# Inverse y transform with stationary constants, no row copies, and Pool's store wait moved

## The chip, the cores and the metric

One core of a Trainium2 chip. The metric is the device time of one execution in microseconds (us), median of three runs. Engines: TensorE (PE), VectorE (DVE), ScalarE (ACT), GpSimd (Pool), SyncE (SP), and 16 DMA engines that SP's and Pool's queues share. All data are float32.

## The reference

The input is `x` (8, 64, 192, 192): batch, channel, height y, width x. For each batch element:

```python
h = group_norm(x, gn1)                       # 8 groups of 8 channels
xf = rfft2(h, axes=(y, x), norm='ortho')     # only modes [:32, :32] are kept
o1 = gelu(complex 16x16 block products with w1, + b1)
o2 = complex block products with w2, + b2
h = irfft2(o2 padded with zeros) + h + x     # spectral layer, two residuals
residual = h
feats = gelu(fe_w @ group_norm(h, gn2) + fe_b)          # 1x1 convolution
shared = mean over 2 of gelu(shared_w[s] @ feats + b)
gate = top-4 softmax of a small network on mean(feats)  # 16 experts
out = shared + sum over the 4 chosen of gate_e * gelu(expert_w[e] @ feats + b) + residual
```

The 2D transforms over 192 points are matrix products with constant cosine and sine tables, since only 32 x 32 modes are kept.

## The kernel before

The kernel has two stages, each a loop over the 8 batch elements.

**Spectral stage.** For each batch element x is loaded in 8 tiles of 8 channels (SP, L342, four slots). PE transforms each tile along y (`f1`, L422), ACT copies the result out (L622), PE turns it (`turn`, L432), ACT copies again (L630). DVE sums the squares of each tile (`squares`, L798). In `modes(b)` PE transforms along x (L453), ACT copies the modes out (L641), PE transposes (L464), DVE copies them (L820) and works out the variance of the first normalisation (L831). Pool raises it to the power -0.5 (L733) and DVE goes on with it (L833 to L839). Two products with `w1` and `w2` follow (PE L479 and L484, ACT L647, DVE L843), a transpose (PE L496, ACT L650 into `st_modes`), and the statistics of the second normalisation (DVE L848 to L873, Pool's second power L735). Between the steps of batch b the tiles of batch b+1 are worked on: each `tile(q)` call stands at a fixed place of the engine's program, so the order is written out by hand. Engines are tied by semaphores only.

Last in `modes(b)` is the inverse transform along y (PE L521): 8 groups g, each of four matmuls of 384 columns. The stationary operand is a piece of the modes (64 rows by 64 channels), the moving one the constants `iy`. PSUM then holds channels in partitions and, along the row, real and imaginary parts times 192 y. ACT copies each group to the staging buffer `g_st` in `g_all` (L661, 128x768) with a stride over modes. Groups use two pairs of PSUM banks in turn; group g waits for the copy of group g-2.

After the power L735, Pool stores the result to the DRAM scratch `g_scratch` (`store_g`, L322): two halves, each waits for four groups and issues 8 stores of 192 KB. At the foot of its loop Pool waits until all 16 have landed (`s_gst`), and then signals `s_gfree`, for which ACT waits before it writes the staging buffer of the next batch. The next turn of the loop begins with L733. The last batch element is staged in `g_last`, at the end of `big_h`, and stored by SP.

**Expert stage.** Rows of g are loaded back with modes in partitions (`load_g`, L356, `g_all` as mode, channel, y). x is loaded a second time with channels in partitions. The image is worked on in 24 units of 2 rows in each quarter. For each unit Pool copies a piece of `g_all` to `g_row` (L751), so that 64 channels of one y stand side by side; PE uses that as the stationary operand of the inverse transform along x (`srows`, L543); DVE adds it to x (L917). PE and ACT form the features (L554, L681). 54 blocks per batch element follow, 18 shared and 36 of experts: PE L579, ACT's gelu L690 to one of three `y_buf`, DVE's add L935 into `big_h`. The add of a last expert block of a step of 1024 columns lets SP store that step (L369) and, when this has landed, load the same columns of the next batch element (L351); its first unit stands five blocks behind that add.

The power L759 and L761 of the gate are Pool's too, after the copies of the batch element.

## Time and profile before

| | |
|---|---|
| runs (three) | 1822.68, 1824.56, 1827.53 us; median 1824.56 |
| profiled execution | 1820.26 us, span 1818.4 |
| busy, share of the span | PE 85%, DVE 83%, ACT 72%, Pool 24% |
| DMA | 282.2 MB, mean 155 GB/s |
| granted TensorE clock, mean | 0.968 |
| adds L935 | 288 of experts, mean 2392 ns; 144 shared, mean 2298 ns |
| Pool copies L751 | 192, mean 1528 ns |
| stores L322 on Pool | 112 of 192 KB, median 8.5 us from issue to landing |

The span is the time from the first instruction to the last; the execution's own time is 1.9 us longer. A share is an average over both stages: the spectral stage ends at about 498 us, the expert stage fills the rest. A chain row names what the end of the program had to wait for, one piece after the other; a bracket in a timeline row is the time that the engine sat idle before the instruction, and what released it.

### The profile page before, as it was taken

How to read it: one execution, taken by the hardware profiler on the slowest of the kernel's cores; microseconds unless marked ns; L12 is line 12 of the kernel's file. 1: busy time of each engine (PE TensorE's matmuls, PEld its weight loads, DVE VectorE, ACT ScalarE, POOL GpSimd, SP SyncE). 2: the span in 40 equal slices, each digit the busy share in tenths (PEclk: the TensorE clock that was granted, in tenths of full speed). 3: DMA queues.
4: the chain of work that ended last, by engine and by line, in shares of the span. 5: the costliest groups of instructions: out<-in, count | busy, mean ns of one | idle time of the engine just before them, and what ended most of it. 6: DMA issues, size and time to landing. Idle time of an engine off the chain costs nothing.

```text
span 1818.4 us, 39699 instructions
## 1 busy us (share of the span) xinstructions
PE 1548.8 (85%) x15696; PEld 607.7 (33%) x15696; DVE 1510.8 (83%) x1662; ACT 1301.7 (72%) x1479; POOL 436.4 (24%) x367
## 2 busy tenths in 40 slices
PE   4889898898577899899889988988998898889885
PEld 2444444444232233233323323332332333233211
DVE  3566655666357999999999999999999999999998
ACT  2454444545256888888888888888888888788786
POOL 2022022221122133233223322322331331233100
PEclk8999999999899999999999999999999999999998
DMA  9998799875980776377377637636763773677034
GB/s 215 220 235 214 196 247 245 232 202 139 211 193 4 169 176 145 74 180 171 70 161 177 153 73 181 163 77 155 176 161 73 167 176 77 141 184 166 4 94 116
DMA packets 100569, 282.20 MB, mean 155 GB/s; under 512 B 22488, under 2 KB 22816, under 8 KB 98384
## 3 DMA queue, kind: packets, MB, share of 16 engines
q1 hardware_dynamic: 92192, 256.06, 60.3%
q0 software_dynamic: 8240, 24.20, 4.7%
q8 instruction: 99, 1.62, 0.4%
q14 instruction: 38, 0.31, 0.1%
HBM read 179.56 MB, written 100.66 MB: 154 GB/s over the span
## 4 chain that ended last, share of the span: by engine, by line
DVE 28%; issue 15%; DMA 15%; PE 9%; ACT 6%; SPq 1%; POOL 1%; DVEq 0%; ACTq 0%; POOLq 0%
DVE big_h L935 24%; DMA big_h<-x 8%; DMA out<-big_h 7%; PE ps L579 5%; ACT y_buf L690 5%; DVE big_h L917 2%; PE ps L543 2%; PE ps L554 1%; POOL gt L759 1%; ACT big_f L681 1%; SPq L351 1%; SPq L369 1%; PE ps L521 0%; DVE cmp_b L961 0%; DVE cmp_a L962 0%
## 5 line engine op out<-in xcount | busy, mean ns | idle before, releaser
L935 DVE SCALAR_TENSOR_TENSOR big_h<-y_buf,gate,big_h 128x2048 f32<-128x2048 f32 x288 | 688.8, 2392 | 17.4 <-DVE big_h L935 0.5
L690 ACT ACTIVATE y_buf<-ps,w_sel 128x1024 f32<-128x1024 f32 x576 | 612.3, 1110 | 68.7 <-DVE big_h L935 48.0
L579 PE MATMUL ps<-big_f,w_sel 64*64 64x512 f32 x4608 | 587.7, 605 | 60.6 <-ACT y_buf L690 58.2
L751 POOL COPY g_row<-g_all 128x256 f32<-128x256 f32 x192 | 292.9, 1528 | 689.3 <-PE ps L543 562.6
L690 ACT ACTIVATE y_buf<-ps,w_cols 128x1024 f32<-128x1024 f32 x288 | 309.2, 1111 | 71.7 <-DVE big_h L935 45.5
L579 PE MATMUL ps<-big_f,w_sh 64*64 64x512 f32 x2304 | 310.1, 635 | 57.6 <-ACT y_buf L690 56.5
L935 DVE SCALAR_TENSOR_TENSOR big_h<-y_buf,big_h 128x2048 f32<-128x2048 f32 x144 | 330.9, 2298 | 11.7 <-ACT y_buf L690 5.8
L579 PEld LDWEIGHTS ps<-big_f,w_sel 64*64 64x64 f32 x4608 | 151.2, 132 | 457.1 <-ACT y_buf L690 321.4
L917 DVE SCALAR_TENSOR_TENSOR big_h<-big_h,gt,ps 128x768 f32<-128x768 f32 x192 | 193.1, 1006 | 45.6 <-PE ps L543 31.7
L681 ACT ACTIVATE big_f<-ps,gt 128x1024 f32<-128x1024 f32 x144 | 160.5, 1115 | 77.4 <-PE ps L554 76.8
L798 DVE CUSTOM_DVE_ANT_0 big_h<-big_h 128x576 f32<-128x576 f32 x256 | 177.9, 754 | 42.5 <-DMA big_h<-x 37.6
L543 PE MATMUL ps<-c_ix,g_row 64*64 64x192 f32 x3072 | 166.3, 328 | 38.5 <-DVE big_h L917 36.3
L422 PE MATMUL ps<-big_h,c_by 64*64 64x384 f32 x1536 | 148.3, 519 | 28.3 <-DMA big_h<-x 28.3
L543 PEld LDWEIGHTS ps<-c_ix,g_row 64*64 64x64 f32 x3072 | 115.0, 132 | 167.7 <-POOL g_row L751 86.6
L579 PEld LDWEIGHTS ps<-big_f,w_sh 64*64 64x64 f32 x2304 | 83.7, 137 | 231.4 <-issue 230.3
L554 PE MATMUL ps<-big_h,fe_b 64*64 64x512 f32 x1152 | 153.9, 591 | 3.4 <-ACT big_f L681 2.9
L622 ACT ACTIVATE big_f<-ps 128x768 f32<-128x768 f32 x64 | 52.0, 812 | 133.8 <-PE ps L422 133.8
L422 PEld LDWEIGHTS ps<-big_h,c_by 64*64 64x64 f32 x1536 | 58.0, 140 | 101.1 <-issue 93.6
L322 POOL DMA_DIRECT2D g_scratch<-g_all x112 | 76.6, 692 | 59.7 <-ACT g_all L661 50.9
L630 ACT ACTIVATE big_f<-ps 96x512 f32<-96x512 f32 x128 | 69.0, 588 | 21.2 <-PE ps L432 20.5
L432 PE MATMUL ps<-c_eye,big_f 128*96 128x128 f32 x512 | 71.2, 284 | 8.0 <-ACT big_f L630 8.0
L432 PEld LDWEIGHTS ps<-c_eye,big_f 128*96 128x96 f32 x512 | 55.0, 130 | 44.7 <-issue 44.5
(151 smaller groups left out, 737.6 us busy)
## 6 DMA issues: line engine op xcount, KB each, us to landing
big_h<-x SPq DMA_DIRECT2D x224, 576.0 KB, 7.4
out<-big_h SPq DMA_DIRECT2D x144, 512.0 KB, 5.4
g_all<-g_scratch SPq DMA_DIRECT2D x32, 768.0 KB, 10.8
g_scratch<-g_all POOLq DMA_DIRECT2D x112, 192.0 KB, 8.5
big_h<-x SPq DMA_DIRECT2D x48, 384.0 KB, 5.2
g_scratch<-big_h SPq DMA_DIRECT2D x16, 192.0 KB, 3.9
w_sel<-p_experts SPq DMA_DIRECT2D x32, 32.5 KB, 1.7
y_buf<-k_ws POOLq DMA_DIRECT2D x1, 512.0 KB, 11.5
```

Of the source, the lines that this page charges most:

```text
L322: eng.dma_start(g_dram[bass.ds(b, 1), h, m:m + 8].rearrange("b m c y -> (b c) m y"), source[rows, odd * 8 + half * 4:odd * 8 + half * 4 + ...
L422: i = mm(ps[to, k, 0:2 * W], con["by"][rows, r * KR:(r + 1) * KR], xt[s][rows, u, :, r, :], start=(r == 0), stop=(r == YR - 1))
L432: i = nc.tensor.transpose(ps[0:HH, 2 + xc, c * P:(c + 1) * P], t_sb[q % 2][:, c, xc * HH:(xc + 1) * HH], con["eye"][:, :])
L543: i = mm(ps[to, 4 + q, r * W:(r + 1) * W], g_row[k, u % 2, p, r, :], con["ix"][k, :], start=True, stop=True)
L554: i = mm(ps[to, 6 + p, :], fe_b[k, :], h_q[k, q, v * BANK:(v + 1) * BANK], start=True, stop=True)
L579: i = mm(ps[to, 2 * c + q, :], w[rows, :], big_f[rows, v * PAIR + p * BANK:v * PAIR + (p + 1) * BANK], start=True, stop=True)
L681: a(big_f[:, v * PAIR:(v + 1) * PAIR].rearrange("p (a n) -> p a n", a=2), ps[:, 6:8, :], ACT.Gelu, bias=gt[:, 10:11], accum_out=gf_parts[: ...
L690: a(y_buf[m % YBUFS][:, :, c, :], ps[:, 2 * c:2 * c + 2, :], ACT.Gelu, bias=bias).then_inc(s_gelu, 1)
L751: nc.gpsimd.tensor_copy(g_row[:, u % 2], g_y[:, :, u * UROW:(u + 1) * UROW]).then_inc(s_grow, 1)
L798: i = v.tensor_tensor_reduce(out=sq[q % 2][:, c, :], in0=xv, in1=xv, scale=1.0, scalar=0.0, op0=MUL, op1=ADD, accum_out=sq_cg[:, n:n + 1])
L917: stt(hv, hv, gt[:, 11:12], ps[:, 4:6, 0:UPIX], MUL, ADD).then_inc(s_h, 1)
L935: stt(hv, y_buf[m % YBUFS].rearrange("p q j n -> p q (j n)"), 0.5 if i < SBLOCKS else gate[:, k:k + 1], hv, MUL, ADD)\
```

## The change

The inverse transform along y swaps its operands: the constants `iy` (64 y values at a time) are stationary, the modes move, 512 columns at a time. There are now 3 blocks of 64 y times 2 halves of the modes, `GSTEPS` = 6 groups. PSUM holds y in partitions (real parts above, imaginary below) and modes times channels along the row. ACT copies 128x1024 without a stride. The scratch in DRAM is laid out as batch, mode, y, channel; a store moves 64 y by 16 modes by 64 channels, 12 stores of 256 KB for a batch element. `load_g` brings modes into partitions and y, channel along the row, so `srows` takes its stationary operand from `g_all` itself: `g_row`, its copies and its semaphore are gone. The mode order of the constants `ix` is adapted.

Pool issues the two stores of each group as soon as this is staged, for the last batch element too. It looks for the landing of the stores of the batch before only after the first power.

```diff
+GY = 64
+GSTEPS = H // GY * 2
+GSTORES = GSTEPS * 2 * 16
...
-    ix = np.concatenate([ix[0::2], ix[1::2]]).reshape(KR, W)
+    ix = ix.reshape(2, 8, 2, 2, W).transpose(3, 0, 2, 1, 4).reshape(KR, W)
...
-        g_dram = nc.dram_tensor("g_scratch", [B, 2, KR, C, HH], F32, kind="Internal").ap()
+        g_dram = nc.dram_tensor("g_scratch", [B, KR, H, C], F32, kind="Internal").ap()
...
-        g_all = sb("g_all", [P, C, HH])
-        g_row = sb("g_row", [P, 2, 2, UROW, C])
+        g_all = sb("g_all", [P, HH, C])
...
             def load_g(b, part):
-                c = slice(part * C // 2, (part + 1) * C // 2)
-                for h in range(2):
-                    sp.dma_start(g_all[h * KR:(h + 1) * KR, c], g_dram[bass.ds(b, 1), h, :, c].rearrange("b m c y -> (b m) c y"))\
-                      .then_inc(s_gall, 16)
+                for h, rows in enumerate(halves):
+                    y = h * HH + part * QROW
+                    sp.dma_start(g_all[rows, part * QROW:(part + 1) * QROW].rearrange("p y c -> p (y c)"),
+                                 g_dram[b, :, y:y + QROW].rearrange("m y c -> m (y c)")).then_inc(s_gall, 16)
...
-            store_g(sp, B - 1, g_last, s_glast)
-            for part in range(2):
-                sp.wait_ge(s_glast[part], 8 * 16)
+            sp.wait_ge(s_glast, GSTORES)
...
-                    sp.wait_ge(s_grow, (b + 1) * UNITS)
+                    sp.wait_ge(s_srow, OPEN + (b + 1) * UNITS)
...
-                    for u, to in enumerate(halves):
-                        for odd, r in enumerate(halves):
-                            i = mm(ps[to, 4 + 2 * (g % 2) + odd, 0:2 * H], st_v[r, u * 8 + g, :], con["iy"][r, :],
-                                   start=True, stop=True)
+                    y, n = g // 2 * GY, g % 2 * BANK
+                    for ri, to in enumerate(halves):
+                        for odd, k in enumerate(halves):
+                            i = mm(ps[to, 4 + 2 * (g % 2) + odd, :], con["iy"][k, ri * H + y:ri * H + y + GY],
+                                   st_modes[k, n:n + BANK], start=True, stop=True)
...
-                pe.wait_ge(s_grow, b * UNITS + u + 1)
+                if u == 0:
+                    pe.wait_ge(s_gall, (b + 1) * 64)
...
-                            i = mm(ps[to, 4 + q, r * W:(r + 1) * W], g_row[k, u % 2, p, r, :], con["ix"][k, :], start=True, stop=True)
+                            i = mm(ps[to, 4 + q, r * W:(r + 1) * W], g_all[k, p * QROW + u * UROW + r, :], con["ix"][k, :], start=True, stop=True)
...
-                    a((g_st if tiles else g_last)[:, g::8].rearrange("p n r y -> p n (r y)"), ps[:, bank:bank + 2, 0:2 * H], ACT.Copy)\
-                        .then_inc(s_gw, 1)
+                    a((g_st if tiles else g_last)[:, g].rearrange("p (a n) -> p a n", a=2), ps[:, bank:bank + 2, :], ACT.Copy).then_inc(s_gw, 1)
...
-            def modes(b, store):
+            def modes(b, source, stored, first=False):
                 pool.wait_ge(s_var, 2 * b + 1)
                 nc.gpsimd.tensor_tensor(st[:, 6:7], st[:, 5:6], mhalf[:, 0:1], ALU.pow).then_inc(s_rstd, 1)
+                if not first:
+                    pool.wait_ge(s_gst, b * GSTORES)
+                pool.sem_inc(s_gfree, 1)
                 pool.wait_ge(s_var, 2 * b + 2)
                 nc.gpsimd.tensor_tensor(st[:, 25:26], st[:, 24:25], mhalf[:, 0:1], ALU.pow).then_inc(s_rstd, 1)
-                if store:
-                    store_g(pool, b, g_st, s_gst)
-
-            with pool.Fori(0, B - 1) as b:
-                modes(b, True)
-                for half in range(2):
-                    pool.wait_ge(s_gst[half], (b + 1) * 8 * 16)
-                pool.sem_inc(s_gfree, 1)
-            modes(B - 1, False)
-
-
-            g_y = g_all[:, :, :].rearrange("p c (a y) -> p a y c", a=2)
-
-            def rows(b, u):
-                pool.wait_ge(s_srow, OPEN + b * UNITS + u - 1)
-                nc.gpsimd.tensor_copy(g_row[:, u % 2], g_y[:, :, u * UROW:(u + 1) * UROW]).then_inc(s_grow, 1)
+                for g in range(GSTEPS):
+                    y, m = g // 2 * GY, g % 2 * 16
+                    pool.wait_ge(s_gw, OPEN + b * GSTEPS + g + 1)
+                    for ri, rows in enumerate(halves):
+                        pool.dma_start(g_dram[bass.ds(b, 1), ri * MODES + m:ri * MODES + m + 16, y:y + GY].rearrange("b m y c -> (b y) m c"),
+                                       source[rows, g].rearrange("p (m c) -> p m c", c=C)).then_inc(stored, 16)
+
+            modes(0, g_st, s_gst, first=True)
+            with pool.Fori(1, B - 1) as b:
+                modes(b, g_st, s_gst)
+            modes(B - 1, g_last, s_glast)
```

## Rows read from the trace of the kernel before

**Rows 1.** Head of the page: span and instructions.

```profile
span 1818.4 us, 39699 instructions
```

**Rows 2.** Busy us by stretch: PE, PEld, DVE, ACT, POOL; clock, DMA share, GB/s.

```profile
60.00:110.00 50.00, 45.48 (x540) 25.09 (x536) 34.40 (x110) 24.43 (x36) 1.84 (x3) 0.99 0.96 207
110.00:460.00 350.00, 305.06 (x3440) 151.45 (x3432) 213.24 (x626) 166.66 (x231) 82.19 (x123) 0.96 0.83 215
...
361.00:367.00 6.00, 3.49 (x4) 1.17 (x4) 4.38 (x14) 0.00 (x0) 0.56 (x1) 0.56 1.03 248
...
515.00:1811.00 1296.00, 1134.89 (x11056) 399.13 (x11048) 1219.46 (x817) 1083.63 (x1176) 331.24 (x199) 0.98 0.57 132
```

**Rows 3.** Timeline of ACT, L641: start, us, instruction [idle before].

```profile
72.63 1.02 ACT L641 ACTIVATE big_f<-ps 128x1024 f32<-128x1024 f32 x1 [5.96 <-PE ps L453]
...
122.64 1.02 ACT L641 ACTIVATE big_f<-ps 128x1024 f32<-128x1024 f32 x1 [4.90 <-PE ps L453]
...
459.33 1.02 ACT L641 ACTIVATE big_f<-ps 128x1024 f32<-128x1024 f32 x1 [6.20 <-PE ps L453]
```

**Rows 4.** Timeline of all engines, 350 to 375 us.

```profile
355.49 0.15 DVE L831 TENSOR_SCALAR st<-st 128x1 f32<-128x1 f32 x1
...
361.00 0.56 POOL L733 TENSOR_TENSOR st<-st,mhalf 128x1 f32<-128x1 f32 x1 [8.70 <-DMA g_scratch<-g_all]
361.59 0.16 DVE L833 TENSOR_TENSOR st<-st,w_cols 128x1 f32<-128x1 f32 x1 [5.95 <-POOL st L733]
...
363.51 3.78 PE L479 MATMUL ps<-big_f,w_w 128*128 128x512 f32 x4 [6.32 <-DVE big_f L839]
```

**Rows 5.** Timeline of PE, 83 to 87 us.

```profile
84.44 1.98 PE L479 MATMUL ps<-big_f,w_w 128*128 128x512 f32 x4 [1.05 <-DVE big_f L839]
```

**Rows 6.** Waits of the whole span: total us, times, longest.

```profile
DVE st L833 <- POOL st L733: 32.0, 8, 6.2
...
DVE st L869 <- POOL st L735: 5.3, 8, 0.7
```

**Rows 7.** Timeline of PE, 388 to 402 us and 503 to 506 us.

```profile
390.40 1.52 PE L521 MATMUL ps<-c_iy,big_f 64*64 64x384 f32 x16
...
397.01 5.37 PE L453 MATMUL ps<-big_f,c_bx 96*64 96x512 f32 x24
...
503.58 1.07 PE L554 MATMUL ps<-big_h,fe_b 64*64 64x512 f32 x8
```

**Rows 8.** DMA view of 337 to 342.5, 343 to 354 and 451 to 466 us.

```profile
q1 hardware_dynamic: 595, 1.30, 105.5%
...
g_scratch<-g_all POOLq DMA_DIRECT2D x8, 192.0 KB, 8.7
...
DMA packets 1263, 3.55 MB, mean 323 GB/s; under 512 B 247, under 2 KB 247, under 8 KB 1263
...
q0 software_dynamic: 890, 2.77, 81.8%
...
DMA packets 1005, 3.12 MB, mean 208 GB/s; under 512 B 246, under 2 KB 246, under 8 KB 1004
```

**Rows 9.** Timeline, stores: Pool's of batch 6, SP's of batch 7.

```profile
450.02 11.02 POOL L322 DMA_DIRECT2D g_scratch<-g_all  x16 [7.27 <-ACT g_all L661]
...
494.70 13.99 SPq L322 DMA_DIRECT2D g_scratch<-big_h  x16
```

**Rows 10.** Expert adds: costliest groups (busy, mean ns), and line L935 (min/median/max).

```profile
L935 DVE SCALAR_TENSOR_TENSOR big_h<-y_buf,gate,big_h 128x2048 f32<-128x2048 f32 x288 | 688.8, 2392 | 17.4 <-DVE big_h L935 0.5
...
L935 DVE SCALAR_TENSOR_TENSOR big_h<-y_buf,gate,big_h x288: 2334/2350/2556, 601.5 to 1808.9; 128x2048 f32<-128x2048 f32 x144
```

**Rows 11.** The chain in order of time: start, us, what.

```profile
655.88 2.35 DVE big_h L935
...
665.20 7.82 DMA big_h<-x
...
692.57 2.35 DVE big_h L935
```

More of the change, by code:

```diff
@@ L280, in build @@
         s_xt = [sem(f"xt_loaded{s}") for s in range(SLOTS)]
-        s_gst, s_glast = ([sem(f"{name}_stored{half}") for half in range(2)] for name in ("g", "last_g"))
+        s_gst, s_glast = sem("g_stored"), sem("last_g_stored")
         s_f1, s_t, s_tr, s_tt = sem("f1_done"), sem("t_written"), sem("t_turned"), sem("turned_written")
@@ L312, in alone @@
             eng.sem_inc(s_passed, 1)
-        def store_g(eng, b, source, stored):
-            for half in range(2):
-                eng.wait_ge(s_gw, OPEN + b * 8 + half * 4 + 4)
-                for u, rows in enumerate(halves):
-                    for odd in range(2):
-                        for h in range(2):
-                            m = odd * MODES + u * 16 + half * 8
-                            eng.dma_start(g_dram[bass.ds(b, 1), h, m:m + 8].rearrange("b m c y -> (b c) m y"),
-                                          source[rows, odd * 8 + half * 4:odd * 8 + half * 4 + 4, :, h * HH:(h + 1) * HH]
-                                          .rearrange("p n r y -> p (n r) y")).then_inc(stored[half], 16)
         @block.sync
@@ L369, in store @@
                     sp.dma_start(out_c[b, p, :, :, cols], h_q[rows, :, cols]).then_inc(s_store[n % SSEMS], 16)
-            for part in range(2):
-                sp.wait_ge(s_gst[part], (B - 1) * 8 * 16)
+            sp.wait_ge(s_gst, (B - 1) * GSTORES)
             for part in range(2):
@@ L378, in _ @@
                 load_x(0, n)
-            store_g(sp, B - 1, g_last, s_glast)
-            for part in range(2):
-                sp.wait_ge(s_glast[part], 8 * 16)
+            sp.wait_ge(s_glast, GSTORES)
             for n in range(3, STEPS):
@@ L445, in modes @@
                 pe.wait_ge(s_tt, OPEN + (b + 1) * NG)
-                pe.wait_ge(s_gw, OPEN + b * 8 - 1)
+                pe.wait_ge(s_gw, OPEN + b * GSTEPS - 1)
                 tt_k = tt.rearrange("p h (k r) c -> p h r k c", r=2)
@@ L459, in modes @@
                 pe.wait_ge(s_xk, b + 1)
-                pe.wait_ge(s_gw, OPEN + b * 8)
+                pe.wait_ge(s_gw, OPEN + b * GSTEPS)
                 to_c = con["eye"][:, :].rearrange("p (h r k) -> p r h k", h=2, r=2)
@@ L502, in modes @@
                 alone(pe)
-                for g in range(8):
+                for g in range(GSTEPS):
                     if g == 1:
@@ L580, in conv @@
                 i.then_inc(s_conv, 1)
-            pe.wait_ge(s_gw, OPEN + B * 8)
+            pe.wait_ge(s_gw, OPEN + B * GSTEPS)
             srows(0, 0)
@@ L652, in modes @@
                 if tiles:
-                    act.wait_ge(s_gfree, OPEN + b)
-                for g in range(8):
+                    act.wait_ge(s_gfree, b + 1)
+                for g in range(GSTEPS):
                     if g == 1:
@@ L724, in _ @@
             nc.gpsimd.memset(mhalf[:, :], -0.5).then_inc(s_half, 1)
-            pool.sem_inc(s_gfree, OPEN)
             pool.wait_ge(s_half, 1)
```

16 lines of the change are left out of this document (6 added, 10 removed).

## The prediction

> **What bounds the kernel now.** I read the span first [rows 1], then the stretches, then one batch of each stage. In the spectral stage (to 460 us) no engine is full: from 110 to 460 us PE is busy 305 of 350 us, DVE 213, Pool 82, the DMA engines 83% [rows 2]. So a chain of waits sets it. In the expert stage (515 to 1811 us) DVE is busy 1219 of 1296 us [rows 2]: DVE bounds it.
>
> The chain of one spectral batch shows the first cost. DVE writes the variance (L831) at 355.5, Pool takes its power (L733) only at 361.0 and DVE goes on at 361.6 [rows 4]. Pool stood in `wait_ge(s_gst)` at the foot of its loop: it waited for the landing of the stores of the batch before. DVE's wait for this first power is 32.0 us over eight batches; the same wait for the second power, where nothing stands ahead, is 5.3 us [rows 6]. So the landing costs 32.0 - 5.3 = 26.7 us. In the same gap PE goes idle for 6.3 us, and the four matmuls after it take 3.78 us [rows 4] where in batch 0, after 1.05 us idle, they take 1.98 [rows 5]; the granted clock is 0.56 of full from 361 to 367 us [rows 2], near the lower of its two levels.
>
> Both costs stand in the period of a batch. ACT's eviction L641 starts at 72.6, 122.6 and, six periods later, 459.3 us [rows 3]. The first period has no stores before it and no stall: 50.0 us. The other six take (459.3 - 122.6) / 6 = 56.1.
>
> **The change, part by part.**
>
> *Pool's wait moves behind the first power.* Pool waits for the landing after L733's power, before it frees the staging buffer for ACT. In the trace the landing was over at 361.0 [rows 4], and the first eviction into g_all comes some 20 us later, so nothing is late behind it. The second power and the stores are what is queued behind it on Pool; they come later still. If every period fell to 50.0 the gain is 6 x 6.1 = 36.7 us: about 25 us of stall, the rest clock. In the last batch the stall is 26.7 less those 25 and batch 0's nothing, about 2.4 us; its four matmuls may regain part of 1.8 us. I take 3.5.
>
> *Inverse y transform.* Eight groups of four matmuls of 384 columns become six of four matmuls of 512: 12,288 columns a batch both times. Seven groups take from 390.40 to 397.01 us, 6.6 us, with PE and ACT alternating over two pairs of banks [rows 7]. A group of 512 columns is 1.07 us on PE, where two groups of 384 are 1.52 [rows 7]; with 1.02 us for ACT's 1024 columns (L641) [rows 3], a pair takes 1.1 + 1.0 and 0.2 of handing over, 2.3 us. Five groups: two pairs and one, 5.8 us. The first group gains 0.2 us in length. Saved 0.6 us a batch, 4 us over the seven that lie on the chain. It could be 0 to 8.
>
> *No row copies.* 192 copies leave Pool. `srows` read g_all directly, the same matmuls with the same 64 stationary columns; PE waited for DVE there, not for the copy. What the copies cost is DVE's time: an add that begins while a copy runs takes 2.5 us, not 2.35. Mean less median, 2392 - 2350 ns, over 288 adds is 12.1 us [rows 10]; the 144 shared adds carry some 2 more. Some of it won't come back. After the add of step 1, 4 or 7 the tile goes out, the next tile comes in and DVE waits for it: the add ends at 658.2, the load begins at 665.2 and takes 7.8 us, the next unit starts at 673.0; this is 14.8 us of a cycle of 692.6 - 655.9 = 36.7 [rows 11]. In that 40% an earlier add only waits longer for the DMA. 14 x 0.6 = 8 us. Bounds: 4 (everything near a load lost) and 14. ACT and PE are 84% and 88% busy there [rows 2], so they don't take over for 1%.
>
> *Stores: other runs, other order.* Per batch 16 stores of 512 runs of 384 B become 12 of 1024 runs of 256 B: equal bytes, 12,288 runs for 8,192. The trace has no 256 B store. Below: equal bytes, equal time. Above: equal time per run, half as much again. Stores alone move 3.12 MB in 15 us, some 28 ns per run and engine; beside loads 3.55 MB go in 11 us, so mixed traffic is faster, and there 2.77 MB of stores, 7,200 runs, hold 81.8% of the engines, 20 ns per run [rows 8]. Per run the stores would need 12,288 x 20 / 16 = 15.4 us of all engines, not 10.2; per byte 10.2. I take a little over the lower end, 12, as fewer bytes go with the last burst: two of twelve stores are issued a group early.
>
> The Trainium skill (DMA: Bandwidth & Descriptors, "Why small descriptors are slow (HBM only)") counts 3 cycles of overhead per run beside one for each 32 B. An estimate by it: three runs of 256 B cost 33 cycles, two of 384 B cost 30, 10% more; the sum would then be 11.2 us. No row here shows a 256 B run of this kind.
>
> Loads alone are 9.4 MB a batch: at 248 GB/s (361 to 367 us) 38 us, at the 207 GB/s and share 0.96 of 60 to 110 us 44 us [rows 2]; I take 41. Stores are 12 more. The 11 mixed us would have taken 15 or 16 apart, so mixing saves 4: 49 us, where the period is to be 49.4. The DMA engines become full. Issue on Pool: 16 took 11.0 us [rows 9]; 12 with twice the runs, between 8.3 and 16.5 us, from the second group on, off the chain as the next power is due 16 us after the last eviction.
>
> Against this speaks what stands in the trace from 337 to 342.5 us: eight stores are issued and not one software packet moves; only the hardware queue does, while DVE runs its squares [rows 8]. From 343, with DVE idle, 81.8% of the engines' time goes to stores. Moving them earlier therefore brings little, and twice the runs have to be written in the same gap of DVE.
>
> The Trainium skill (SBUF — State Buffer, "SBUF: two separate sides") names this: Pool can't write descriptors while DVE holds the shared port pair. By that rule the trace agrees, with 0 of 8 stores moved in 5.5 us.
>
> *Last batch.* Its stores leave SP (14.0 us of issue from 494.7 [rows 9]) for Pool. SP now waits for them before tile 3 of the expert stage. Pool can start them at the first group and DVE is mostly idle, so they land by 505 to 512. I cost it at nothing; the cover is some 5 us by which tile 3 comes before its unit. The g load of the next batch waits for the last `srows` in place of the last copy, both done before the wait for the experts' indices that stands ahead of it on SP.
>
> **Sum.** 36.7 + 3.5 + 4 + 8 = 52 us. From it I take 6 us for full DMA queues and for a power that comes a little late, about 1 us a batch: 46. The profiled execution took 1820.3 us (span 1818.4), the median of the runs is 1824.6. 1824.6 - 46 = 1778.6, about **1779 us**, 2.5% less.
>
> **Rivals.**
>
> *A. Pool's backlog takes the wait's place.* The stores' descriptors are written late, the power stands behind them on Pool. For: nothing moved while DVE was busy [rows 8], and the runs grow by half. Against: all were under way some 11 us after DVE stopped, and the power is due 12 us after. If 3 us of stall stay a batch, with half the clock's cost, a period gains 2 us, not 6: 12 + 2 + 4 + 8 = 26, 1799 us.
>
> *B. DMA engines bound the spectral stage.* At 20 ns a run: 41 + 15.4 - 4 = 52.4 us a period. For: share 0.83 already, 1.0 in bursts [rows 2, 8]. Against: every tile lands before PE wants it. Gain 3.7 x 6 + 3.5 + 8 = 34, 1791 us.
>
> *C. Slower: small stores cost their lone price even beside loads.* At 28 ns a run [rows 8] stores take 21.5 us; 41 + 21.5 - 4 = 58.5 us a period, 2.4 over 56.1. It decides from about 25 ns a run. 6 x 2.4 = 14 lost, and the last batch's stores come some 6 us late for tile 3, less 8 in the expert stage: +12, 1837 us.
>
> *D. The copies were free.* DVE's waits for tiles take all: the expert stage gives 0, 1787 us.
>
> **Numbers.** Forecast 0.58, A 0.12, B 0.16, C 0.04, D 0.08; 0.02 for something unseen. The range reaches from 1768 (the whole 52, and 5 more from the copies) to 1798, into A and over B and D. A measurement here can't tell less than 0.3% (5.5 us) from no change. Faster 0.93, same 0.02, slower 0.05.
>
> **What would show it.** Right: DVE's L833 waits 0.6 us for the power, as for the second one; the four matmuls of L479 take 1.98 us in all batches; L641 comes every 49.4 to 51 us; the stage ends some 40 us earlier; all expert adds are 2.35 us. A: L833 still waits 2 us or more, and the power follows the stores' issue. B: PE's L422 waits for x tiles. C: longer periods with DMA share 1. It would be wrong if the period without a stall isn't 50 us once stores run beside it: batch 0 had none.

## The result and the profile after

The changed kernel takes 1764.81 us (median of four runs, 1763.4 to 1767.77), the kernel before 1826.05 us beside it (1822.68 to 1828.92). The ratio is 0.9667, 95% interval 0.9644 to 0.9691: 3.3% less. The forecast was 1779 us with a range of 1768 to 1798, so the sign is the one forecast, but the time lies 3 us below the range. The profiled execution took 1763.55 us, its span is 1761.9.

The page of the changed kernel, the head and four of its lines (costliest groups: busy us, mean ns | idle before, and what ended it):

```profile
span 1761.9 us, 38896 instructions
...
q0 software_dynamic: 8752, 27.34, 5.5%
...
L918 DVE SCALAR_TENSOR_TENSOR big_h<-y_buf,gate,big_h 128x2048 f32<-128x2048 f32 x288 | 676.2, 2348 | 17.4 <-DVE big_h L918 0.5
...
L900 DVE SCALAR_TENSOR_TENSOR big_h<-big_h,gt,ps 128x768 f32<-128x768 f32 x192 | 193.6, 1008 | 50.2 <-PE ps L533 33.2
...
L731 POOL DMA_DIRECT2D g_scratch<-g_all x84 | 69.0, 828 | 59.1 <-issue 31.6
```

The expert add (L918, before L935) has a mean of 2348 ns, where [rows 10] show 2392: 12.6 us of DVE over 288 adds. A store costs Pool 828 ns of issue; [rows 9] give 11.02 us for 16, 0.69 each.

ACT's eviction of the modes (L631, before L641) dates the batches of the spectral stage. The timeline of ACT in the changed kernel, batches 0, 1 and 7:

```profile
71.72 1.02 ACT L631 ACTIVATE big_f<-ps 128x1024 f32<-128x1024 f32 x1 [6.07 <-PE ps L441]
120.97 1.02 ACT L631 ACTIVATE big_f<-ps 128x1024 f32<-128x1024 f32 x1 [4.68 <-PE ps L441]
...
416.50 1.02 ACT L631 ACTIVATE big_f<-ps 128x1024 f32<-128x1024 f32 x1 [5.98 <-PE ps L441]
```

Seven periods take 416.50 - 71.72 = 344.8 us, each 49.25 (all seven lie between 49.2 and 49.3). In [rows 3] they take 386.7. The place where Pool's wait stood, in the timeline of all engines, batch 5:

```profile
327.04 0.15 DVE L814 TENSOR_SCALAR st<-st 128x1 f32<-128x1 f32 x1
327.27 0.56 POOL L721 TENSOR_TENSOR st<-st,mhalf 128x1 f32<-128x1 f32 x1 [11.10 <-DVE st L814]
...
327.87 0.16 DVE L816 TENSOR_TENSOR st<-st,w_cols 128x1 f32<-128x1 f32 x1 [0.68 <-POOL st L721]
...
329.78 1.98 PE L467 MATMUL ps<-big_f,w_w 128*128 128x512 f32 x4 [1.05 <-DVE big_f L822]
```

Pool now waits for DVE (11.10 us of idle, ended by L814), not DVE for Pool. DVE loses 0.68 us, PE is idle for 1.05 us instead of 6.32, and the four matmuls take 1.98 us instead of 3.78 [rows 4, 5]. That holds in batches 0 to 6; in batch 7, where PE has no more x tiles to work on, they take 3.69.

The waits of the whole span (total us, times, longest):

```profile
POOL g_scratch L731 <- issue: 32.0, 7, 10.1
...
DVE big_h L900 <- DMA big_h<-x: 16.5, 23, 1.2
DVE st L816 <- POOL st L721: 5.4, 8, 0.7
DVE st L852 <- POOL st L726: 5.3, 8, 0.7
```

The wait for the first power fell from 32.0 us [rows 6] to 5.4. The first line is new and will matter: Pool itself stands still in the middle of its stores.

Stretches of the changed kernel (busy us: PE, PEld, DVE, ACT, POOL; clock, DMA share, GB/s):

```profile
110.00:416.00 306.00, 288.05 (x3324) 144.84 (x3320) 213.35 (x624) 164.57 (x215) 71.94 (x92) 1.00 0.91 245
110.00:460.00 350.00, 314.55 (x3652) 157.58 (x3648) 229.39 (x665) 174.19 (x225) 84.75 (x108) 0.98 0.92 243
```

From 110 to 460 us the clock is 0.98 against 0.96 in [rows 2], up to 416 us it is full; the DMA engines went from a share of 0.83 at 215 GB/s to 0.92 at 243. So they did fill up further. But from 60 to 440 us the waits show 0.3 us of DVE for one x tile and none of PE.

**Where 56.5 us of span went.** Spectral stage: the start is 0.9 us earlier, the seven periods 41.9 us shorter, the last batch (from its L631 to the end of its last eviction) took 39.2 us and takes 35.6. Together 46.4. Expert stage, from the first unit to the end of the last add: 499.6 to 1811.2 before, 453.2 to 1755.1 after, 1311.7 us against 1301.9, 9.8 less. The tail gives 0.3. The medians differ by more than the spans, 61.2 us: the profiled execution of before lies 5.8 us under the median of its runs, that of after 1.3.

### The profile page after: what moved, and what is told of

Read it like the earlier page. It is cut to its first block, busy times and chain, and to the rows that moved or that the text cites. A ratio compares the mean times of both kernels' runs of the same rounds, so it can differ in the third digit from the quotient of the medians.

```text
span 1761.9 us, 38896 instructions
## 1 busy us (share of the span) xinstructions
PE 1529.7 (87%) x15568; PEld 574.5 (33%) x15568; DVE 1496.9 (85%) x1662; ACT 1302.0 (74%) x1463; POOL 145.7 (8%) x159
## 4 chain that ended last, share of the span: by engine, by line
DVE 29%; PE 20%; DMA 20%; issue 18%; ACT 7%; POOL 3%; SPq 2%; POOLq 0%; DVEq 0%; ACTq 0%; PEldq 0%
DVE big_h L918 24%; DMA big_h<-x 12%; DMA out<-big_h 8%; PE ps L569 6%; ACT y_buf L679 4%; PE ps L410 4%; PE ps L420 2%; PE ps L533 2%; PE ps L544 2%; DVE big_h L900 2%; POOL g_scratch L731 1%; ACT big_f L670 1%; POOL gt L742 1%; PE ps L467 1%; PE ps L510 1%
## 5 line engine op out<-in xcount | busy, mean ns | idle before, releaser
L918 DVE SCALAR_TENSOR_TENSOR big_h<-y_buf,gate,big_h 128x2048 f32<-128x2048 f32 x288 | 676.2, 2348 | 17.4 <-DVE big_h L918 0.5
L918 DVE SCALAR_TENSOR_TENSOR big_h<-y_buf,big_h 128x2048 f32<-128x2048 f32 x144 | 329.3, 2287 | 11.8 <-ACT y_buf L679 5.9
L569 PEld LDWEIGHTS ps<-big_f,w_sel 64*64 64x64 f32 x4608 | 141.1, 132 | 466.7 <-ACT y_buf L679 333.8
L900 DVE SCALAR_TENSOR_TENSOR big_h<-big_h,gt,ps 128x768 f32<-128x768 f32 x192 | 193.6, 1008 | 50.2 <-PE ps L533 33.2
L533 PE MATMUL ps<-c_ix,g_all 64*64 64x192 f32 x3072 | 164.4, 329 | 27.6 <-DVE big_h L900 25.5
L533 PEld LDWEIGHTS ps<-c_ix,g_all 64*64 64x64 f32 x3072 | 107.2, 133 | 163.7 <-DVE big_h L900 147.7
L569 PEld LDWEIGHTS ps<-big_f,w_sh 64*64 64x64 f32 x2304 | 79.3, 137 | 236.6 <-issue 235.5
L742 POOL TENSOR_TENSOR gt<-twos,gt 128x1 f32<-128x1 f32 x8 | 20.2, 2520 | 1101.5 <-DVE gt L928 1101.5
L620 ACT ACTIVATE big_f<-ps 96x512 f32<-96x512 f32 x128 | 69.0, 588 | 18.8 <-PE ps L420 18.2
L731 POOL DMA_DIRECT2D g_scratch<-g_all x84 | 69.0, 828 | 59.1 <-issue 31.6
```

The costliest lines, as they stand in the source:

```text
L533: i = mm(ps[to, 4 + q, r * W:(r + 1) * W], g_all[k, p * QROW + u * UROW + r, :], con["ix"][k, :], start=True, stop=True)
L569: i = mm(ps[to, 2 * c + q, :], w[rows, :], big_f[rows, v * PAIR + p * BANK:v * PAIR + (p + 1) * BANK], start=True, stop=True)
L620: i = a(dst, src, ACT.Copy)
L731: pool.dma_start(g_dram[bass.ds(b, 1), ri * MODES + m:ri * MODES + m + 16, y:y + GY].rearrange("b m y c -> (b y) m c"), source[rows, g].re ...
L900: stt(hv, hv, gt[:, 11:12], ps[:, 4:6, 0:UPIX], MUL, ADD).then_inc(s_h, 1)
L918: stt(hv, y_buf[m % YBUFS].rearrange("p q j n -> p q (j n)"), 0.5 if i < SBLOCKS else gate[:, k:k + 1], hv, MUL, ADD)\
```

## The experiments

Eleven kernels were run, the first of them the changed kernel once more. In the measurements "stage" is the expert stage as above, and "the wait" is that of DVE for the first power. A run of a store is one unbroken piece of DRAM that it writes, here 128, 256 or 384 B. An expert or shared add takes about 2.3 us or, lengthened, about 2.5 us; those over 2.45 us are counted as long. The first eviction of the modes starts between 70.8 and 76.2 us in these kernels, also where their edits stand behind it, so periods and stage are the closer measure.

**The changed kernel again.**

> The changed kernel once more, as the anchor for the others of this call. Both theories: span 1758 to 1766 us, seven equal periods of 49.2 us between the evictions of the modes, expert stage (first unit to last add) 1302 us. If the profiled span is well under its own median, the gap between profile and median is that of the measurement and not of the change.

Measured: 1765.19 us, ratio to before 0.9692 (0.9657 to 0.9727), span 1760.0; periods 49.3, stage 1300.9. The following kernels are read against this.

**Only the wait is moved.** The kernel before, with stores, transform and copies as they were:

```diff
-            def modes(b, store):
+            def modes(b, store, first=False):
                 pool.wait_ge(s_var, 2 * b + 1)
                 nc.gpsimd.tensor_tensor(st[:, 6:7], st[:, 5:6], mhalf[:, 0:1], ALU.pow).then_inc(s_rstd, 1)
+                if not first:
+                    for half in range(2):
+                        pool.wait_ge(s_gst[half], b * 8 * 16)
+                pool.sem_inc(s_gfree, 1)
...
-                for half in range(2):
-                    pool.wait_ge(s_gst[half], (b + 1) * 8 * 16)
-                pool.sem_inc(s_gfree, 1)
```

> The kernel before with one edit: Pool looks for the landing after the first power instead of at the foot of its loop. Stores, copies and transform are those of before. Theory: stall and clock are both the wait's, so the six later periods fall from 56.1 to 50.0 us, the four matmuls with w1 to 1.98 us in every batch but the last, the last batch's power comes 2.4 us earlier: 39 to 41 us less than before, 1779 us in span; the expert stage stays at 1311 us. Rival (DMA engines full without the stall): periods of 51 to 53 us, 20 to 30 us less. Against the changed kernel's 49.2 us the period gives the price of the transform: 0.8 us a batch.

Measured: 1785.84 us, ratio 0.9803 (0.9768 to 0.9838); span 1776.8, 41.6 less than before. ACT's timeline, batches 0 and 7, and a wait:

```profile
71.36 1.02 ACT L641 ACTIVATE big_f<-ps 128x1024 f32<-128x1024 f32 x1 [6.07 <-PE ps L453]
...
421.36 1.02 ACT L641 ACTIVATE big_f<-ps 128x1024 f32<-128x1024 f32 x1 [6.20 <-PE ps L453]
...
DVE st L834 <- POOL st L732: 5.4, 8, 0.7
```

The period is (421.36 - 71.36) / 7 = 50.00 us, exactly that of batch 0 before the change. So of the seven periods' 41.9 us the wait gives 386.7 - 350.0 = 36.7. The last batch falls from 39.2 to 35.4 us, so its whole gain is the wait's too. The other 350.0 - 344.8 = 5.2 us, 0.75 a batch, I put down to the new transform; no experiment changes the transform without the stores, but the time lies where the transform stands, from ACT's copy into `st_modes` to the next L641 or L631: 26.0 us here, 25.3 in the changed kernel. The stage is as before, 1311.8 us with 76 adds over 2.45 us. The median lies 7 us above this profiled execution (1778.49; the other three took 1785.8 to 1787.1), so it shows only 37 us against the 1823.24 of the kernel before beside it, and leaves 21 us instead of 15 to stores, transform and copies; the terms are read from the spans.

**Only the wait is put back.** The changed kernel, with `wait_ge(s_gst)` and `s_gfree` at the foot of Pool's loop:

```diff
-                if not first:
-                    pool.wait_ge(s_gst, b * GSTORES)
-                pool.sem_inc(s_gfree, 1)
...
                 modes(b, g_st, s_gst)
+                pool.wait_ge(s_gst, (b + 1) * GSTORES)
+                pool.sem_inc(s_gfree, 1)
```

> The changed kernel with Pool's wait back at the foot of its loop, everything else new. In the changed kernel the last packet of a batch's stores starts 0.7 to 7 us after the next power, some 24 us for the six later batches, plus 1.5 us of landing each. Theory: the power waits for it, some 33 us in all, and TensorE's clock falls behind the longer waits: 35 to 45 us more than the changed kernel. Rival (the earlier issue of each group's stores had done the work and the wait's place matters little): under 10 us more.

Measured: 1812.33 us, ratio 0.9946 (0.9928 to 0.9964), 47 us over the changed kernel, more than the wait brought in the old surroundings. Timeline of batch 3, and the wait's total:

```profile
253.12 0.56 POOL L721 TENSOR_TENSOR st<-st,mhalf 128x1 f32<-128x1 f32 x1 [11.16 <-DMA g_scratch<-g_all]
253.71 0.16 DVE L815 TENSOR_TENSOR st<-st,w_cols 128x1 f32<-128x1 f32 x1 [9.84 <-POOL st L721]
...
255.63 3.78 PE L467 MATMUL ps<-big_f,w_w 128*128 128x512 f32 x4 [10.22 <-DVE big_f L821]
...
DVE st L815 <- POOL st L721: 41.1, 8, 9.8
```

The old layout lost 32.0 us here [rows 6], the new one 41.1. The wait's move carries the change, and it is worth more with the new stores than with the old. By batches, 1 to 7, the wait is 3.5, 9.5, 9.8, 8.3, 2.7, 3.0 and 3.7 us here, and 4.2, 6.2, 3.8, 4.0, 6.0, 4.2 and 3.0 in the kernel before. So the new stores don't land later throughout: the three long waits of this kernel follow the three batches in which Pool stood still for 8 to 10 us in the middle of its stores, and the two long ones of the kernel before follow its two such stands, of 4.2 and 4.3 us. When Pool stands still is taken up behind the experiments with more stores.

**The copies put back, contiguous.** The changed kernel, and on Pool for each unit a copy to a `g_row` that nobody reads; the next load of g waits for the last copy.

```diff
+            g_y = g_all[:, :, :].rearrange("p (a y) c -> p a y c", a=2)
...
+                for u in range(UNITS):
+                    pool.wait_ge(s_srow, OPEN + b * UNITS + u - 1)
...
+                    nc.gpsimd.tensor_copy(g_row[:, u % 2], g_y[:, :, u * UROW:(u + 1) * UROW]).then_inc(s_grow, 1)
```

> The changed kernel with Pool's row copies as an idle load: the same 192 copies of 128x256, paced by the same semaphore, into a tile that nobody reads. Theory: 70 to 80 of the 432 adds take 2.5 us instead of 2.35 and the expert stage gets 8 to 10 us longer, 1311 us, as before the change. Rival 1: all of 14 us comes. Rival 2 (the copies were free and the 10 us came from the removed dependence of TensorE on Pool): the expert stage stays within 2 us of 1302.

Measured: 1767.65 us, ratio 0.9706 (0.967 to 0.9741); stage 1302.5 us, one add over 2.45. The 192 copies are back and cost DVE next to nothing. Something else about the old ones did.

**The copies put back, with the old stride.** The same, but `g_y` reads `g_all` in the order channel, y, as the copies before the change did:

```diff
-            g_y = g_all[:, :, :].rearrange("p (a y) c -> p a y c", a=2)
+            g_y = g_all[:, :, :].rearrange("p y c -> p (y c)").rearrange("p (c a y) -> p a y c", c=C, a=2)
```

> The changed kernel with the idle load of 192 copies as in the run of copies brought back, but each reads with the stride of the kernel before (neighbouring elements 384 B apart) and writes the same 256 elements in a row. Contiguous, a copy alone took 0.39 us (strided 0.59 before the change) and only 1 of 432 adds was long. Theory now: a copy delays an add only when it outlasts the gap between two adds, so the stride made the cost: some 70 to 80 adds of 2.5 us again, expert stage 1309 to 1313 us where the changed kernel has 1301 to 1302. Rival: the cost came from TensorE's wait for the copies, so adds stay at 2.35 us and the stage at 1301 to 1303 us.

Measured: 1775.14 us, ratio 0.9734 (0.9708 to 0.9761); stage 1311.1 us, 76 adds over 2.45, as in the kernel before. Copies and adds of this kernel (ns, least/median/most), then a stretch of its timeline in which two copies run beside seven adds:

```profile
L749 POOL COPY g_row<-g_all x192: 601/1686/2717, 458.2 to 1634.7; 128x256 f32<-128x256 f32 x192
...
L927 DVE SCALAR_TENSOR_TENSOR big_h<-y_buf,gate,big_h x288: 2335/2350/2557, 559.1 to 1764.4; 128x2048 f32<-128x2048 f32 x144
...
1038.78 17.47 DVE L927 SCALAR_TENSOR_TENSOR big_h<-y_buf,gate,big_h 128x2048 f32<-128x2048 f32 x7
1045.50 3.68 POOL L749 COPY g_row<-g_all 128x256 f32<-128x256 f32 x2 [18.87 <-DMA g_all<-g_scratch]
```

The same of the kernel with contiguous copies:

```profile
L749 POOL COPY g_row<-g_all x192: 390/1430/2515, 457.2 to 1625.2; 128x256 f32<-128x256 f32 x192
...
1034.73 17.09 DVE L927 SCALAR_TENSOR_TENSOR big_h<-y_buf,gate,big_h 128x2048 f32<-128x2048 f32 x7
1041.12 3.60 POOL L749 COPY g_row<-g_all 128x256 f32<-128x256 f32 x2 [18.53 <-DMA g_all<-g_scratch]
```

In both, a copy lasts 1.8 us beside adds. With the stride, seven adds take 17.47 us, without it 17.09: 0.19 us for each copy. The quickest copy takes 601 ns with the stride and 390 without, 211 ns more, and the longest add is 2557 - 2350 = 207 ns over the median. What an add loses is as long as what the stride adds to a copy. The Trainium skill (SBUF — State Buffer, "SBUF: two separate sides") has a DVE instruction with two SBUF inputs and a GpSimd instruction that reads SBUF exclude each other, the later one waiting until the earlier has ended. The trace agrees in that copies stretch to 2.5 and 2.7 us beside adds of 2.35; how 390 ns pass between two adds unseen isn't settled here.

PE reads `g_all` directly in all three kernels, so the 9 to 10 us aren't PE's wait for a copy either.

**The power a little later.** The changed kernel, with idle work on Pool ahead of the first power: one more power, and a copy of 512 elements (short) or two of 1024 (long).

```diff
             def modes(b, source, stored, first=False):
                 pool.wait_ge(s_var, 2 * b + 1)
+                nc.gpsimd.tensor_tensor(idle[:, :], st[:, 5:6], mhalf[:, 0:1], ALU.pow)
+                nc.gpsimd.tensor_copy(y_buf[0][:, 1, 0], y_buf[0][:, 0, 0])
```

> The changed kernel with 1.8 to 2.2 us of idle work on Pool (one power of a column and one copy of 128x512) ahead of the first power of each batch. Theory: DVE's wait grows from 0.68 to 2.5 to 2.9 us, TensorE's idle stretch stays short enough for the clock (the four matmuls stay at 1.98 us, as they did behind a wait of 2.67 us), the period grows by just the delay, 49.2 to 51.2 us; 14 to 17 us more. Rival (the clock costs in proportion to the wait): matmuls of 2.3 us or more and a period of over 51.8 us.

> The same with 5 to 5.6 us of idle work (a power and two copies of 128x1024). Theory: the wait grows to about 6 us, the clock falls during it, the four matmuls take 3.78 us in every batch but the first, and the period grows by the delay and 2.5 us of clock, to 57 us: some 60 us more. Rival (the clock has nothing to do with the wait): 1.98 us and 54.6 us.

Measured, short: 1781.21 us, ratio 0.9767 (0.9735 to 0.9799). The delay came out at 1.1 us, less than intended. Timeline, batches 1 and 2:

```profile
139.09 0.16 DVE L819 TENSOR_TENSOR st<-st,w_cols 128x1 f32<-128x1 f32 x1 [1.75 <-POOL st L724]
...
141.00 1.98 PE L468 MATMUL ps<-big_f,w_w 128*128 128x512 f32 x4 [2.13 <-DVE big_f L825]
...
189.40 0.16 DVE L819 TENSOR_TENSOR st<-st,w_cols 128x1 f32<-128x1 f32 x1 [1.75 <-POOL st L724]
...
191.32 3.41 PE L468 MATMUL ps<-big_f,w_w 128*128 128x512 f32 x4 [2.13 <-DVE big_f L825]
```

After the same 2.13 us of idle PE, the four matmuls take 1.98 us in one batch, at a granted clock of 1.00, and 3.41 in the next, at 0.56; the periods are either 50.3 or 52.0 us, and the matmuls are slow in four of the first seven batches (in the last one they are slow in the changed kernel too). 50.3 is the 49.25 with the delay of 1.1; the further 1.7 is the clock's. Here my expectation, that so short a delay leaves the clock alone, fell. Nor does the length of the idle stretch alone decide: with the wait put back, PE was idle for 3.05 us in batch 5 and the matmuls still took 1.98.

Measured, long: 1803.73 us, ratio 0.9919 (0.9891 to 0.9948). Batch 1:

```profile
136.62 0.16 DVE L820 TENSOR_TENSOR st<-st,w_cols 128x1 f32<-128x1 f32 x1 [3.16 <-POOL st L725]
138.53 3.78 PE L468 MATMUL ps<-big_f,w_w 128*128 128x512 f32 x4 [3.54 <-DVE big_f L826]
```

The delay is 3.16 - 0.68 = 2.5 us, the period 54.5: 5.3 us more, so the clock (0.50 during the four matmuls) takes another 2.8, now in every batch (a little less in batch 0). The first microseconds on this wait cost double. The old stall fits: in batch 5 it was 5.95 - 0.68 = 5.3 us over the wait's own length [rows 4], and the period there was 57.7, 7.7 over the undisturbed 50.0, which leaves 2.4 for the clock.

**Runs of 128 B.** The changed kernel with each store cut in two halves of the channels: 24 stores of 1024 runs of 128 B.

```diff
-GSTORES = GSTEPS * 2 * 16
+GSTORES = GSTEPS * 4 * 16
...
+                        for c in (slice(0, C // 2), slice(C // 2, C)):
+                            pool.dma_start(g_dram[bass.ds(b, 1), ri * MODES + m:ri * MODES + m + 16, y:y + GY, c].rearrange("b m y c -> (b y) m c"),
+                                           source[rows, g].rearrange("p (m c) -> p m c", c=C)[:, :, c]).then_inc(stored, 16)
```

> The changed kernel with each store cut in two of 32 channels: 24 stores of 1024 runs of 128 B per batch, equal bytes, twice the runs and twice Pool's issue time. Theory A (runs of this size go at a price per byte, the DMA engines have room): same time within 4 us, stores landed before they matter. Theory B (price per run; the forecast's fear): stores hold the engines 6 to 10 us longer a batch, x tiles come late, periods of 52 us and more, 20 to 60 us more. Theory C (Pool's issue, 24 x 0.83 = 20 us and stalls of up to 10 us, reaches into the next power): the wait for the power grows to several us in some batches.

Measured: 1827.21 us, ratio 1.0031 (1.001 to 1.0053): the whole gain is gone. The stage is unchanged, 1301.8 us; the loss is in the spectral stage. Of the 67.3 us of span, 55.1 are in the seven periods, which reach 64.3 us, 7.8 in the last batch and 4.5 in the start. The waits:

```profile
POOL g_scratch L732 <- issue: 75.8, 13, 8.9
DVE st L817 <- POOL st L721: 53.6, 8, 12.8
```

The DMA engines aren't fuller than in the changed kernel (share 0.87 against 0.92 from 110 to 460 us): Pool's issue of stores reaches into the power. But this doubles the number of runs and of issues alike, and halves the length of a run.

**Runs of 256 B, twice the stores.** Each store cut in two halves of the modes: 24 stores of 512 runs of 256 B. Runs and bytes as in the changed kernel, twice the issues.

```diff
+                        for k in (0, 8):
+                            pool.dma_start(g_dram[bass.ds(b, 1), ri * MODES + m + k:ri * MODES + m + k + 8, y:y + GY].rearrange("b m y c -> (b y) m c"),
+                                           source[rows, g].rearrange("p (m c) -> p m c", c=C)[:, k:k + 8]).then_inc(stored, 16)
```

> The changed kernel, with each store halved by modes: 24 stores a batch of 512 runs of 256 B instead of 12 of 1024 runs of 256 B. Bytes, runs and run length are those of the changed kernel, only the number of issues doubles (the kernel with 128 B runs doubled issues and runs together and lost 62 us). Theory (what hurt there is the number of runs, which fill Pool's queue and stop its issue): an issue of 512 runs takes 0.69 us as before the change, 24 of them 16.6 us a batch, done before the next power is due 16 us after the last eviction; Pool's stall on its issue stays near 32 us in all, the power wait at 0.68 us, the periods at 49.3 us, the time at 1765 to 1768 us. Rival (the number of issues hurts): Pool reaches the power 3 us late or more, the four matmuls after it take 3.78 us, periods 52 us or more, time 1785 us or more.

Measured: 1773.92 us, ratio 0.9724 (0.9696 to 0.9753). 9 of the 62 us: twice the issues cost little, the other 53 come with twice the runs of half the length. But not nothing, as my theory had it. The periods of batches 2 and 3 are 53.9 and 52.5 us, the others 49.2 to 49.7. Pool's timeline, the stores of batch 1 and the power of batch 2:

```profile
153.92 0.54 POOL L726 TENSOR_TENSOR st<-st,mhalf 128x1 f32<-128x1 f32 x1 [23.03 <-DVE st L851]
155.31 2.78 POOL L732 DMA_DIRECT2D g_scratch<-g_all  x4 [0.85 <-issue]
160.33 2.04 POOL L732 DMA_DIRECT2D g_scratch<-g_all  x3 [2.24 <-ACT g_all L651]
169.73 11.57 POOL L732 DMA_DIRECT2D g_scratch<-g_all  x17 [7.36 <-issue]
181.31 0.57 POOL L721 TENSOR_TENSOR st<-st,mhalf 128x1 f32<-128x1 f32 x1
```

Seven stores go, then Pool stands for 7.36 us, then the other 17 follow at 0.68 us each, and the power comes directly behind the last. DVE waited 2.41 us, and the clock fell with it (3.78 us for the four matmuls). The same place of the changed kernel, batch 3 to 4:

```profile
253.04 1.68 POOL L731 DMA_DIRECT2D g_scratch<-g_all  x2
258.77 5.71 POOL L731 DMA_DIRECT2D g_scratch<-g_all  x7 [4.05 <-ACT g_all L651]
274.58 2.45 POOL L731 DMA_DIRECT2D g_scratch<-g_all  x3 [10.10 <-issue]
278.02 0.56 POOL L721 TENSOR_TENSOR st<-st,mhalf 128x1 f32<-128x1 f32 x1 [0.99 <-DVE st L814]
```

Here nine go, Pool stands for 10.10 us, and three follow. Pool is ready 0.99 us before the power is due. That is all the room the changed kernel has in this batch, where my forecast had counted on 16 us behind the last eviction. The stores of the two batches before, 1 and 2:

```profile
155.22 1.81 POOL L731 DMA_DIRECT2D g_scratch<-g_all  x2 [0.84 <-issue]
160.26 0.82 POOL L731 DMA_DIRECT2D g_scratch<-g_all  x1 [3.23 <-ACT g_all L651]
169.06 7.32 POOL L731 DMA_DIRECT2D g_scratch<-g_all  x9 [7.98 <-issue]
...
203.78 1.68 POOL L731 DMA_DIRECT2D g_scratch<-g_all  x2
209.53 3.27 POOL L731 DMA_DIRECT2D g_scratch<-g_all  x4 [4.06 <-ACT g_all L651]
221.70 4.89 POOL L731 DMA_DIRECT2D g_scratch<-g_all  x6 [8.91 <-issue]
```

Counted from the first store of the program (12 in batch 0), Pool stands after store 15, 30 and 45. It does so again after 75; after 60, with everything landed long before, the gap is 0.60 us. In the kernel with 24 stores of 1024 runs it is after 15, 30, 45 and so on to 165; with 512 runs of 256 B after 31, 62, 93, 124 and 155. Only in the last batch do the stands fall elsewhere. 15 stores of 1024 runs are 15,360 runs and 31 of 512 are 15,872; one store more would make 16,384 both times. The bytes don't agree: 15 stores are 3,840 KB in the changed kernel and 1,920 KB in the one with runs of 128 B. In these kernels Pool goes on only when every store ahead has moved, 0.9 to 1.6 us after their last packet (here 274.58 after 273.58). So the stands follow the count of runs issued, and not DVE, whose squares had ended at 266.5. That makes twice the runs dear (Pool idle on its issue for 75.8 us) and twice the issues cheap (25.1 us, where the changed kernel has 32.0). The kernel before, with 512 runs of 384 B, stands after store 31 too, but next only after 79, and goes on while some 4.5 stores are still under way. What in the chip sets the count, and why that kernel differs, no experiment here shows.

One reading of the forecast can be tested on the same traces, that DVE's squares hold the stores' packets back. Three stretches of the changed kernel (busy us: PE, PEld, DVE, ACT, POOL; clock, DMA share, GB/s):

```profile
400.80:402.30 1.50, 0.79 (x9) 0.70 (x6) 0.70 (x5) 1.33 (x3) 1.49 (x2) 1.00 0.01 3
441.64:448.10 6.46, 5.50 (x26) 1.93 (x30) 1.12 (x8) 2.05 (x2) 3.29 (x5) 0.55 1.04 230
110.60:112.60 2.00, 1.91 (x16) 0.34 (x15) 1.95 (x10) 1.63 (x3) 1.95 (x3) 1.00 1.02 304
```

At 441.64 the stores of batch 7 begin, and for 6.46 us not one of their packets moves, with DVE busy for 1.12 us of it and the DMA engines full of loads (share 1.04). At 400.80 those of batch 6 begin, with nothing else on the DMA engines (share 0.01), and the first packet moves after 1.4 us. And from 110.60 to 112.60, with DVE busy for 1.95 of 2.00 us, 158 packets of stores move. So in these stretches the first packet is late where the DMA engines are busy with loads, whatever DVE does.

**The last batch's stores on SP.** The changed kernel, but SP issues the twelve stores of the last batch:

```diff
             for n in range(3):
                 load_x(0, n)
+            for g in range(GSTEPS):
+                y, m = g // 2 * GY, g % 2 * 16
+                sp.wait_ge(s_gw, OPEN + (B - 1) * GSTEPS + g + 1)
+                for ri, rows in enumerate(halves):
+                    sp.dma_start(g_dram[bass.ds(B - 1, 1), ri * MODES + m:ri * MODES + m + 16, y:y + GY].rearrange("b m y c -> (b y) m c"),
+                                 g_last[rows, g].rearrange("p (m c) -> p m c", c=C)).then_inc(s_glast, 16)
             sp.wait_ge(s_glast, GSTORES)
...
-            modes(B - 1, g_last, s_glast)
+            modes(B - 1, g_last, s_glast, store=False)
```

> The changed kernel, but SP issues the twelve stores of the last batch instead of Pool, behind the loads of the first three x tiles of the expert stage. Theory (the move of these stores to Pool was worth nothing either way): the stores are issued in some 11 to 12 us of SP, tile 3 comes later but before its unit, the first unit and the end move by less than 2 us, time 1763 to 1768 us. Rival (Pool's early start is what keeps tile 3 in time): a wait of DVE for an x tile of 3 us or more in the first 20 us of the expert stage, time 1769 us or more.

Measured: 1768.91 us, ratio 0.9702 (0.9683 to 0.9721), span 1766.2, 4 us over the changed kernel, near the edge of both expectations. The first unit starts 1.1 us later (454.3), partly in step with the start (first eviction of the modes at 72.4 against 71.7); no new wait for a tile of 3 us appears, the longest is 1.4. Of the span's 4.3 us, 3.2 lie in the expert stage (1305.1 against 1301.9): DVE's waits for x tiles are 19.8 us in 26 places instead of 16.5 in 23. The move to Pool is worth 0 to 4 us; this comparison can't tell nearer.

**A version beyond both: x tiles one unit later.** `LOAD_LAG`, the distance in blocks between a step's last add and the first unit that reads what is loaded over it, goes from 5 to 6; the parts of the gate keep their order against the units.

```diff
-LOAD_LAG = 5
+LOAD_LAG = 6
...
-                if i == 12:
+                if i == 13:
```

> The changed kernel, with one more unit of distance (6 in place of 5) between the add that ends a step of pixels and the unit that first reads the x tile loaded into its place; the parts of the gate keep their places against the units. In the changed kernel DVE waits 16.5 us in 23 places for such a tile (the longest 1.2 us). Theory (DVE bounds the expert stage, so its last wait for a transfer is worth its full length): these waits go, the expert stage takes 1286 to 1293 us instead of 1301, the time is 1750 to 1758 us. Rival (ACT and PE, 84% and 88% busy there, or SP's order of stores and loads take over, and the later unit comes back as a wait elsewhere): the stage stays above 1298 us, the time at 1762 to 1768 us.

Measured: 1745.58 us, ratio 0.9577 (0.9556 to 0.9597), span 1743.2. 19 us less than the changed kernel, more than the 8 to 16 expected. The group of L900 on this kernel's list:

```profile
L900 DVE SCALAR_TENSOR_TENSOR big_h<-big_h,gt,ps 128x768 f32<-128x768 f32 x192 | 193.4, 1007 | 31.9 <-PE ps L533 26.2 <-DMA big_h<-x 5.7
```

DVE's idle time before its units fell from 50.2 us to 31.9, 18.3 less, and the stage from 1301.9 to 1283.1, 18.8 less. From 515 us on not one wait for an x tile is left; I had counted only these 16.5 us, and what PE's late `srows` held was 33.2 us and is 26.2.

## Why the prediction was right or wrong

**The stall and the clock: right, to the microsecond.** 36.7 us over the seven periods were forecast, from the 50.0 us of batch 0. With the wait's move alone every period is 50.00. What the prediction named as its own weak point, that batch 0 ran without stores beside it, did no harm. The last batch was to give 3.5 us and gives 3.6.

**The deduction of 6 us: the step that failed.** "For full DMA queues and for a power that comes a little late, about 1 us a batch" has no counterpart: the wait for the first power is 0.68 us in all eight batches, and no x tile is late by more than 0.3 us. The sum of the terms, 52 us, was the better forecast: 1773 us, inside the range. Its lower bound, 1768, left room for 5 us more from the copies and for nothing more from the start, the transform and the distance between profile and median, which together brought the time under it. I had put the demand on the DMA engines at 49 us a period, next to the 49.4 of the chain, and let the tie cost something. They carried 245 GB/s at a share of 0.91 (110 to 416 us) and PE waited for none of it. A tie between two estimates, one of which rests on rates from stretches with other mixtures, isn't a cost. The argument from DVE's squares doesn't hold either: the stores' first packets were late with the DMA engines full and DVE mostly idle, and packets moved beside squares. So the 5.5 us in which 0 of 8 stores moved are no evidence for the rule cited beside them. The other half, a late power, was real as a danger (0.99 us of room in one batch) but only as a danger: work off the chain costs nothing until it reaches the chain.

**The inverse y transform: right mechanism, size short.** 0.6 us a batch was forecast, 0.75 measured, 5.2 instead of 4 us. Bounds 0 to 8 held it. That these 5.2 us are the transform's is argued from their place, as said, and the last batch gained nothing by it.

**The copies: right place and size, wrong cause.** 8 us were forecast, 9.8 came; all long adds are gone. The share that comes back, 40% lost near loads, was put too high: some 14 us of DVE's time left (12.6 on the experts' adds), and 9.8 of them came through, 70%. But the price wasn't that of a Pool copy beside an add. Contiguous copies, as many and beside adds nearly as long, cost 0.6 to 1.6 us in the stage; the stride of the old layout cost the rest. Rival D, copies for nothing, is out for these copies and holds for contiguous ones.

**The stores: right in that their runs cost nothing here.** A store of 1024 runs lands in 8.3 us in the median, one of 512 runs in 8.5. Rival B (20 ns a run) and C (28 ns) would have given periods of 52.4 and 58.5 us: none is over 49.3. Rival A didn't come, but with twice the runs it does: Pool's stores reach the power, DVE waits for up to 12.8 us, and the gain is gone. What "equal bytes, equal time" and the issue time of 8.3 to 16.5 us missed are Pool's stands of 8 to 10 us, one for every 15 stores. They lengthened the wait from 32.0 to 41.1 us with the wait put back, and behind its new place they fit in, once with 0.99 us to spare.

**The last batch's stores "at nothing":** 0 to 4 us, with those earlier rather than later.

**The start of the sum.** 46 us were taken from the median, 59.8 came off it (1824.6 to 1764.8). The 13.8: 6 from the deduction, 1.2 from the transform, 1.8 from the expert stage, 1.3 from the start, the last batch and the tail, and some 3 because the profiled execution of before lay 4.3 us under that median and the one of after 1.3 under its own. The prediction noted the first of these distances and then treated it as constant. The rest is rounding.

## What to carry to other kernels

Where one engine both waits for a landing and serves a chain, move the wait to just ahead of what needs the landing; the undisturbed first iteration gave the new period here to 0.1 us, and a deduction from it needs a row that shows the new load on the chain. Look also for the room that is left: Pool comes back 1 us before it is due, and shorter runs took the whole gain back. Count the runs of stores issued on Pool, not only the bytes: here it stood still for every 15 stores of 1024 runs until all of them had moved. Once an engine bounds a stage, its own small waits for transfers (16.5 us in 23 places) are worth their full length: more lead gave 19 us.

## What the runs showed of the hardware

- After 1.05 us of idle PE the granted clock stayed up (1.98 us for the four matmuls) in all batches with tiles around them; after 2.13 us it stayed in three of seven batches and fell in four (3.31 to 3.54 us); after 3.05 us it stayed once; after 3.54 us it fell in all (3.78 us, 3.21 in batch 0).
- A Pool copy of 128x256 takes 390 ns contiguous and 601 ns with the stride; only the strided one lengthens DVE's adds, by 0.2 us.
- Issue of a store on Pool: 691 ns with 512 runs, whether of 384 or 256 B, and 828 ns with 1024, whether of 256 or 128 B. It goes by runs, not bytes.
- Up to the last batch Pool's issue stood still after every 15th store of 1024 runs (256 or 128 B) and every 31st of 512 runs of 256 B, until all stores ahead had moved, for up to 10.1 us; in total 32.0 us in the changed kernel and 8.1 in the one with the old stores and the moved wait. What is behind the next store on Pool, here a power of one column, stands too.
- The first packet of a batch's stores moved 6.46 us after the issue with the DMA engines full of loads and DVE busy for 1.12 us, and after 1.4 us with the DMA engines empty; beside DVE busy for 1.95 of 2.00 us, 158 packets moved.
